# Three-pass retrieval scores, a two-part spread of the inverse sums, and another order of steps in the latent attention

### What is the reference?

```python
def retrieve(inputs, keys, ...):            # second of four stages
    xn = (x - mu) * rsqrt(var + BN_EPS) * gamma + beta
    q = (xn @ w_q.T).reshape(b, n, 2, h, kd).transpose(2, 0, 1, 3, 4)
    sim = einsum('pbnhd,hkpd->pbnhk', q, keys)
    s, i = top_k(sim, k)                     # then 8 pairs of 64, two tables, gelu, softmax

def latent_attention(x, latents, ...):      # third stage, 8 batches of 512 rows
    sim = einsum('bhqd,bhfd->bhqf', q * scale, k)      # f: 64 context rows + 512 rows
    alphas = softmax(sim, axis=-1)
    out = einsum('bhqf,bhfd->bhqd', alphas, v)
    return out.transpose(0, 2, 1, 3).reshape(b, Nz, H * Dh) @ Wout

def ternary_ffn(x, weight):                 # fourth stage
    return einsum('bsi,oi->bso', x, ternary(weight) * scale)
```

### Which lines change?

Retrieval: the scores become three products of `F32R` parts (high and low) in place of one 32-bit product. ScalarE makes the high part of the normalised rows, GpSimd the low part, and the score matrix is split once. Latent stage: the inverse sums are split in a high and a low part that lie at rows 0 and 32 of one tile, and the spread is one `F32R` product per tile. The values are weighed in pieces of chunks (0, 1), (2, 3) and (4). ScalarE copies chunk 3 ahead of the exponentials of its slot. The steps on the inverses, the ternary product, its finish and the turning of the next rows each move by one slot or less. At the end of a batch, the products of the next one stand in another order against the weighing.

```diff
-        score_w = sb("b_score_w", [P, C, 2 * H * K])
+        score_hi = sb("b_score_hi", [P, C, 2 * H * K], F32R)
+        score_lo = sb("b_score_lo", [P, C, 2 * H * K], F32R)
...
+            def split_norm_low(j):
+                pool.wait_ge(xnh_ready.sem, xnh_ready.at(j, 1))
+                pool.tensor_tensor(xn_lo[:, :, :], x_norm[:, :, :], xn_hi[:, :, :].bitcast(F32), ALU.subtract) \
+                    .then_inc(xnl_ready.sem, 1)
+
...
                 if more:
+                    split_norm_low(j + 1)
                     split_low(j + 1)
...
                 if t == 0:
-                    pe.wait_ge(xn_ready.sem, xn_ready.at(j, 1))
+                    pe.wait_ge(xnl_ready.sem, xnl_ready.at(j, 1))
                 pe.wait_ge(topk_read.sem, topk_read.at(j, t + 1 - 1))
                 for a in range(2):
                     for c in range(C):
-                        last = pe.matmul(sim_b[a][:, :], x_norm[:, c, t * P:(t + 1) * P],
-                                         score_w[:, c, a * H * K:(a + 1) * H * K], start=(c == 0), stop=(c == C - 1))
+                        rows, cols = slice(t * P, (t + 1) * P), slice(a * H * K, (a + 1) * H * K)
+                        last = three_pass(pe, sim_b[a][:, :], xn_hi[:, c, rows], xn_lo[:, c, rows],
+                                          score_hi[:, c, cols], score_lo[:, c, cols], c == 0, c == C - 1)
...
                 last.then_inc(xn_ready.sem, 1)
+                act.wait_ge(xn_ready.sem, xn_ready.at(j, 1))
+                act.activation(xn_hi[:, :, :], x_norm[:, :, :], ACT.Copy).then_inc(xnh_ready.sem, 1)
...
-        pair_of = sb("c_pair_of", [2 * T, T, 2, DH])
-        inv_rows = sb("c_inv_rows", [2 * T, P])
+        pair_of = sb("c_pair_of", [PART + 2 * T, T, 2, DH], F32R)
+        inv_rows = sb("c_inv_rows", [PART + 2 * T, P], F32R)
...
-        WEIGH = {(2 * c + 2, 3): (c, 0) for c in range(CH)}
-        for fc in (1, 2, 3):
-            WEIGH.update({(2 * c + 3, fc): (c, fc) for c in range(CH - 1)})
-        WEIGH.update({(2 * c + 4, 0): (c, 4) for c in range(CH - 1)})
-
-        INVERT = {(2, 1): 0, (4, 1): 1, (6, 1): 2}
-        TURN_INV = {(2, 2): 0, (4, 2): 1, (7, 1): 2}
-        COPY_INV = {(2, 3): 0, (4, 3): 1, (7, 2): 2}
+        WEIGH = {(2 * c + 2, 3): (c, (0, 1)) for c in range(CH)}
+        WEIGH.update({(2 * c + 3, 2): (c, (2, 3)) for c in range(CH - 1)})
+        WEIGH.update({(2 * c + 4, 0): (c, (4,)) for c in range(CH - 1)})
+
+        INVERT = {(2, 2): 0, (4, 2): 1, (6, 2): 2}
+        TURN_INV = {(2, 3): 0, (4, 3): 1, (7, 2): 2}
+        COPY_INV = {(3, 0): 0, (5, 0): 1, (7, 3): 2}
         SPREAD = {(3, 0): 0, (5, 0): 1, (7, 3): 2}
         KEEP = {(3, 1): 0, (5, 1): 1}
         SCALE_HEADS = {(4, 1): 0, (6, 1): 1}
+
+        TERNARY, FINISH = {(1, 3): 0, (2, 0): 1}, {(2, 0): 0, (2, 1): 1}
+        TURN_ROWS = {(6, 3): 0, (7, 0): 1}
...
+                        if (hh, t) in TURN_INV:
+                            turn_inverses(j, TURN_INV[hh, t], prev, more)
                         turn_and_weigh(hh, t)
                         if prev and (hh, t) == (1, 0):
                             ternary_rows(j - 1)
-                        if prev and hh == 1 and t >= 2:
-                            ternary_product(j - 1, t - 2)
-                        if (hh, t) in TURN_INV:
-                            turn_inverses(j, TURN_INV[hh, t], prev, more)
+                        if prev and (hh, t) in TERNARY:
+                            ternary_product(j - 1, TERNARY[hh, t])
                         if (hh, t) in SPREAD:
                             spread_inverses(j, SPREAD[hh, t])
-                        if more and hh == 6 and t >= 2:
-                            turn_rows(j + 1, t - 2)
+                        if more and (hh, t) in TURN_ROWS:
+                            turn_rows(j + 1, TURN_ROWS[hh, t])
...
-                weigh_values(j, CH - 1, 1, prev)
+                weigh_values(j, CH - 1, (2, 3), prev)
                 if more:
                     unit(j + 1, 6)
-                weigh_values(j, CH - 1, 2, prev)
+                weigh_values(j, CH - 1, (4,), prev)
                 if more:
-                    unit(j + 1, 7)
-                weigh_values(j, CH - 1, 3, prev)
-                weigh_values(j, CH - 1, 4, prev)
-                if more:
-                    unit(j + 1, 8)
-                    unit(j + 1, 9)
+                    for u in (7, 8, 9):
+                        unit(j + 1, u)
                 out_product(j)
...
+                        take_chunks(j, hh, t, (3,))
                         weigh_probs(j, hh, t)
                         if hh == 0:
                             unit(j, 10 + t)
                         if prev and (hh, t) == (1, 0):
                             split_rows(j - 1)
-                        take_chunks(j, hh, t)
+                        take_chunks(j, hh, t, (1, 2, 4))
                         if (hh, t) in KEEP:
                             keep_inverses(j, KEEP[hh, t])
-                        if more and (hh, t) in ((6, 2), (6, 3)):
-                            take_rows(j + 1, t - 2)
-                        if more and (hh, t) == (7, 0):
+                        if more and (hh, t) in TURN_ROWS:
+                            take_rows(j + 1, TURN_ROWS[hh, t])
+                        if more and (hh, t) == (7, 1):
                             take_rows(j + 1, C)
...
-                dve.tensor_copy(inv_rows[:, :], sum_b[1][0:2 * T, 0:P]).then_inc(inv_rows_kept.sem, 1)
+                dve.tensor_copy(inv_rows[0:2 * T, :], sum_b[1][0:2 * T, 0:P]).then_inc(inv_hi_kept.sem, 1)
+                dve.wait_ge(inv_hi_kept.sem, inv_hi_kept.at(j, c + 1))
+                dve.tensor_tensor(inv_rows[PART:PART + 2 * T, :], sum_b[1][0:2 * T, 0:P], inv_rows[0:2 * T, :].bitcast(F32),
+                                  ALU.subtract).then_inc(inv_rows_kept.sem, 1)
...
-                        if prev and (hh, t) == (1, 3):
-                            finish(j - 1, 0)
-                        if prev and (hh, t) == (2, 0):
-                            finish(j - 1, 1)
+                        if prev and (hh, t) in FINISH:
+                            finish(j - 1, FINISH[hh, t])
...
-                        if more and (hh, t) == (7, 1):
+                        if more and (hh, t) == (7, 2):
                             split_low(j + 1)
```

More of the change, by code:

```diff
@@ L534, in retrieve_experts @@
         x_norm = sb("b_x_norm", [P, C, R])
+        xn_hi, xn_lo = sb("b_xn_hi", [P, C, R], F32R), sb("b_xn_lo", [P, C, R], F32R)
         x_rows = sb("b_x_rows", [P, T, D])
@@ L557, in retrieve_experts @@
         raw_in, xn_ready = sig("b_raw_in", 16), sig("b_xn", 1, 1)
+        xnh_ready, xnl_ready = sig("b_xnh", 1), sig("b_xnl", 1)
         xh_ready, xl_ready = sig("b_xh", 1), sig("b_xl", 1, 1)
@@ L652, in turn @@
                 assert chain.n == (2 * POOL_TILE if more else 0), chain.n
+            split_norm_low(0)
             split_low(0)
@@ L682, in _ @@
                         pe.wait_ge(s_act.sem, 6 + n - 3)
-                        pe.wait_ge(s_dve.sem, n - 3)
+                        pe.wait_ge(s_dve.sem, 2 * C + n - 3)
                     for k in range(4):
@@ L688, in _ @@
             pe.wait_ge(s_act.sem, 6 + n)
-            pe.wait_ge(s_dve.sem, n)
+            pe.wait_ge(s_dve.sem, 2 * C + n)
             def scores(j, t):
                 if t == 0:
-                    pe.wait_ge(xn_ready.sem, xn_ready.at(j, 1))
+                    pe.wait_ge(xnl_ready.sem, xnl_ready.at(j, 1))
                 pe.wait_ge(topk_read.sem, topk_read.at(j, t + 1 - 1))
@@ L778, in _ @@
                     act.wait_ge(s_tr.sem, 2 + 2 * a + c + 1)
-                    act.activation(score_w[:, c, a * H * K:(a + 1) * H * K], bank[2 + 2 * a + c][:, :], ACT.Copy) \
+                    act.activation(score_hi[:, c, a * H * K:(a + 1) * H * K], bank[2 + 2 * a + c][:, :], ACT.Copy) \
                         .then_inc(s_act.sem, 1)
@@ L844, in _ @@
         def _(dve):
+            for a in range(2):
+                for c in range(C):
+                    dve.wait_ge(s_act.sem, 2 + 2 * a + c + 1)
+                    cols = slice(a * H * K, (a + 1) * H * K)
+                    dve.tensor_tensor(score_lo[:, c, cols], bank[2 + 2 * a + c][:, :], score_hi[:, c, cols].bitcast(F32), ALU.subtract) \
+                        .then_inc(s_dve.sem, 1)
             n = 0
@@ L1013, in attend_latents @@
     SCALE = DH ** -0.5
+    PART = 32
     ident, neghalf = cst["ident"], cst["neghalf"]
@@ L1059, in attend_latents @@
         invs = sb("c_invs", [P, H * T])
-        pair_of = sb("c_pair_of", [2 * T, T, 2, DH])
-        inv_rows = sb("c_inv_rows", [2 * T, P])
+        pair_of = sb("c_pair_of", [PART + 2 * T, T, 2, DH], F32R)
+        inv_rows = sb("c_inv_rows", [PART + 2 * T, P], F32R)
         inv_cols = sb("c_inv_cols", [P, N])
+        pair_ones = inv_cols[0:2 * T, :].rearrange("k (t e d) -> k t e d", t=T, e=2)
```

(26 more changed lines are left out.)

### What does the profiler show before the change?

One profiled execution on the slowest core, in us unless ns is written; L12 is line 12 of the kernel. 1 busy time (PEld: TensorE's weight loads), 2 busy tenths in 40 slices (PEclk: granted clock), 3 DMA queues, 4 the chain that ended last, 5 costly groups with the idle time before them and its releaser, 6 DMA issues. The chain is left out here.

```text
span 2214.8 us, 41537 instructions
## 1 busy us (share of the span) xinstructions
PE 2051.6 (93%) x14630; PEld 1672.8 (76%) x14630; DVE 1589.0 (72%) x4704; ACT 819.4 (37%) x1563; POOL 417.6 (19%) x428
## 2 busy tenths in 40 slices
PE   5667899999999999999999997899999999999997
PEld 3445889898988998898989897667666666766575
DVE  5764788888888888888888885666565656656553
ACT  4432221122212221122112220665655556565553
POOL 4423233113321333123311330000000000000000
PEclk9877999999999999999999999899999999999999
DMA  5550000000000000000000001202111010101100
GB/s 163 179 180 25 1 15 15 7 8 15 15 12 3 15 15 15 7 8 15 15 7 8 15 10 54 70 11 58 33 34 47 19 47 28 48 24 51 38 20 10
DMA packets 60437, 75.39 MB, mean 34 GB/s; under 512 B 5024, under 2 KB 47264, under 8 KB 60320
## 3 DMA queue, kind: packets, MB, share of 16 engines
q1 hardware_dynamic: 58144, 70.01, 10.4%
q10 hardware_dynamic: 2176, 4.19, 0.5%
HBM read 40.64 MB, written 16.78 MB: 26 GB/s over the span
## 5 line engine op out<-in xcount | busy, mean ns | idle before, releaser
L744 PE MATMUL b_bank<-key_up,key_rows 128*128 128x256 f32 x2048 | 451.1, 380 | 0.4 <-DVE key_rows L960 0.4
L744 PEld LDWEIGHTS b_bank<-key_up,key_rows 128*128 128x128 f32 x2048 | 388.3, 190 | 65.5 <-issue 14.3
L56 PE MATMUL b_bank<-b_x_hi,b_key_lo 128*128 128x256 f32 x1024 | 291.0, 284 | 10.0 <-ACT key_rows L810 10.0
L1675 DVE TENSOR_REDUCE c_nmax<-c_score 128x1 f32<-128x576 f32 x256 | 191.4, 748 | 140.2 <-PE c_score L1328 139.1
L57 PE MATMUL b_bank<-b_x_lo,b_key_hi 128*128 128x256 f32 x1024 | 286.1, 279 | 0.0
L58 PE MATMUL b_bank<-b_x_hi,b_key_hi 128*128 128x256 f32 x1024 | 286.1, 279 | 0.0
L1554 ACT ACTIVATE c_probs<-c_score,c_nmax 128x576 f32<-128x576 f32 x256 | 189.6, 741 | 232.4 <-DVE c_nmax L1675 193.2
L735 PE MATMUL b_bank<-b_weigh_v,b_hot_u 128*128 128x64 f16 x4096 | 234.3, 247 | 0.2 <-DVE key_rows L960 0.2
L735 PEld LDWEIGHTS b_bank<-b_weigh_v,b_hot_u 128*128 128x128 f16 x4096 | 230.1, 125 | 3.3 <-issue 0.3
L1346 PEld LDWEIGHTS c_turn<-ident,c_probs 128*128 128x128 f32 (+1 forms) x1280 | 140.2, 135 | 116.7 <-issue 71.9
L805 ACT ACTIVATE b_expo<-b_delta 128x64 f32<-128x64 f32 x32 | 8.2, 256 | 591.7 <-DVE b_coords L888 591.7
(11 more groups left out here) (223 smaller groups left out, 3344.7 us busy)
## 6 DMA issues: line engine op xcount, KB each, us to landing
c_q_parts<-c_q_parts SPq DMA_DIRECT2D x64, 256.0 KB, 3.7
a_xa<-in_x_dram SPq DMA_DIRECT2D x8, 512.0 KB, 3.6
a_xr<-in_x_dram SPq DMA_DIRECT2D x8, 512.0 KB, 5.1
key_rows<-in_L_ffn_key_in_dram SPq DMA_DIRECT2D x8, 512.0 KB, 4.9
key_up<-in_L_ffn_key_out_dram SPq DMA_DIRECT2D x8, 512.0 KB, 5.9
x_rows<-a_x SPq DMA_DIRECT2D x8, 512.0 KB, 3.8
x_norm_t<-a_xt ACTq DMA_DIRECT2D x8, 512.0 KB, 2.8
b_x_raw<-x_norm_t SPq DMA_DIRECT2D x16, 256.0 KB, 2.7
```

The lines of the kernel that those rows point to most:

```text
L56: pe.matmul(out, w_lo, x_hi, start=start, stop=False)
L744: last = pe.matmul(up_b[t][:, 0:D], gated[:, v, t * P:(t + 1) * P], key_up[:, v, :], start=(v == 0), stop=(v == NV - 1))
L1675: dve.tensor_reduce(out=nmax[:, k:k + 1], in_=score_v[k % 2], op=ALU.max, axis=AXXY, negate=True).then_inc(max_done.sem, 1)
```

### How long did it take before?

| what | value |
|---|---|
| median of three (lowest, highest) | 2216.79 us (2216.56, 2216.93) |
| profiled execution, time | 2216.49 us |
| its span | 2214.8 us |
| TensorE matmul busy | 2051.6 us, 93% |
| VectorE, ScalarE, GpSimd busy | 1589.0, 819.4, 417.6 us |
| retrieval, 255 to 1280 us | TensorE busy 1025.00, VectorE 871.66, ScalarE 232.54, GpSimd 270.31 us; granted clock 1.00 |
| latent stage, 1721 to 2150 us | TensorE busy 403.48, VectorE 260.14, ScalarE 252.35 us; granted clock 1.00 |

### What happened to the run time?

The edit saved 1.0% of the run time.

The kernel after takes 2194.44 us, the median of four executions (2190.47 to 2195.83), against 2216.86 us before (2216.56 to 2217.31). The ratio is 0.9896, 95% interval 0.9879 to 0.9913: 22 us less. The profiled execution took 2190.47 us, the shortest of its four, with a span of 2188.7 us.

What follows compares the result with a forecast made beforehand. TensorE was taken to bound both the retrieval and the latent stretch. The terms -22 + 6 - 19 - 28 - 9 + 22 summed to -50 us, so 2167 us, range 2140 to 2195.

Steps and rivals of the forecast that it cites:

- The scores of the retrieval: Retrieval: twelve passes replace eight records, 0.68 us less a tile, -22; ScalarE's extra split holds products 0.4 us a block, +6.
- The old waits of the latent stage: Latent stage: waits after ScalarE's copies, for new rows and ternary product mostly go as steps move, -28 us over eight batches.
- The spread: Latent stage: four single-pass products take about 0.55 us instead of 1.15 per spread of the inverses, -19 us over 32.
- Pieces of two chunks: Latent weighing: two pieces fewer per head pair save changes of product kind, -9 us; earlier chunk 1 adds waits, +22.
- The rival of the prediction: Whole kernel near 2237 us: all 45 us of new waits, no cheaper spread, old waits only move; chance of slower 0.05.

### Why was the prediction right or wrong?

The forecast of a faster kernel was right, and its range, 2140 to 2195 us, just held the 2194.4. But it put the gain at 50 us and it was 22. Of the missing 28, about 19 are one term: the waits of the latent stage that moved steps were to remove.

**What made the kernel faster.** Two parts: the three-pass scores of the retrieval, and the cheaper spread together with the new order in the latent stage. With the scores alone the kernel took 2208.0 us against 2217.5, 9.5 less. All of the change except the pieces of two chunks took 2181.2 us, 36 less; so the spread and the order together bring 27 of it. The pieces of two then took 13.3 back, which leaves the measured 2194.4.

**The scores of the retrieval, forecast at -16: right for the stage, 6.5 us too much for the kernel.** TensorE is busy all the time there. The forecast was 0.68 us less a tile and 0.4 us more a block, thus 0.96 a block. The blocks went from 71.93 to 70.99 us, 0.94 less: 0.56 and 0.45 us on the two tiles' scores, 0.27 on the products just ahead of them, and 0.37 given back. From the first scores to the first latent output product, the kernel with the scores alone was 15.6 us shorter. Left out was the start: the first scores now wait 3.87 us for ScalarE's and GpSimd's splitting where they waited 1.87 for the low part of the keys, so 2 us are lost once. Over the whole kernel the scores alone gained 9.5 us. In the profiled executions the first scores start 4.7 us later, these 2 us among them, and one more latent batch has a fall of TensorE's clock, 1.6 us. The rest of the 4.7 has no cause in the change that a trace shows: in five profiled kernels with the old scores this start lies anywhere from 199.0 to 202.1 us.

**The old waits of the latent stage, forecast at -28: this is the step that failed.** The prediction took the waits for the new rows, for the ternary rows' low part and for ScalarE's copies (34.4 us in seven batches) as time that mostly goes when the steps move, and counted no new wait that takes its place. The first two did go, 1.76 and 1.24 us a batch. But the new order alone, with nothing else changed, made a batch only 1.07 us shorter (98.00 to 96.93) and the kernel 9.2 us faster (2208.5 against 2217.7). In five slots (a slot is one head's tile of 128 queries) TensorE now comes to the scores before ScalarE has finished the exponentials of two slots before, and waits about 0.3 us in each, 1.5 in all. The wait for the inverse sums grew from 0.74 to 1.01, and the time between TensorE's starts apart from its waits grew by 0.66, most of it (0.49) right behind the turned inverse sums. The wait for ScalarE's copies fell only from 1.7 to 1.2. So of 3.5 us taken away, 2.4 came back: over eight batches 28 us were forecast and 9 measured. ScalarE's early copy of chunk 3, which looked made for that wait, changed nothing: 2208.3 us without it, 2208.5 with it.

**The spread, forecast at -19: nearly right in size, but only because of the new order.** The spread is the product that lays the inverse sums over the rows. The new products take 2.36 instead of 4.33 us a batch. Put into the old order alone, this gained 1.4 us in all (2216.1 against 2217.5): 1.1 us a batch came back as waits for ScalarE's copies, and in five of six batches TensorE's granted clock fell to its lower level (0.50, 1.2 GHz) after a wait of 1.77 us, at 1.6 us each. In the new order, where that wait does not exist, the same edit shortened the batch by 1.95 us, from 96.93 to 94.98, 15.6 us if all eight batches gain as much (an estimate; 13.6 of it stand in the traces of the last seven). Without the falls of the clock the spread alone would have gained about 5 us (an estimate, eight times the 98.0 - 97.4 of a batch that has none). The prediction added the two parts as if they were independent. One by one the four parts changed the time by -9.5, -1.4, -9.2 and +12.5 us, a sum of -7.6; together they brought -22.4. By these figures most of the 15 us between is the spread.

**Pieces of two chunks, forecast at -9 and +22: right in sum by luck, wrong in place.** Weighing the values in pieces of two chunks instead of one was to save 9 us and to cost 22 in new waits. Taking them out of the full change made it 13.3 us faster, and putting them alone into the kernel before made it 12.5 slower. They save more than forecast: 1.7 us a batch (1.5 alone) and not 1.1. A batch became 1.09 us longer all the same (94.98 to 96.07), because the waits grew by 2.8. The price is not where the prediction looked, at the first weighing piece that has to wait for chunk 1: there 0.54 us is lost once a batch. It lies behind the second piece: the next slot has no weighing, and so TensorE comes too early to the turning (the transposes of the probabilities) of the last chunk, whose bank ScalarE has not emptied. There it waits 0.9 to 1.1 us three times a batch, and the turning's waits grow from 1.2 to 3.5 us.

**The rival of the prediction**, slower at 2237 us, had 45 us of new waits at the early piece, a spread that costs as much as before, and old waits that only move. The first two did not come: the wait there is 0.54 us a batch, 4 us over eight, and the spread takes 2.36 instead of 4.33. The third largely did, with 2.4 of 3.5 us a batch, and it is this part of the rival that the sum of the forecast lacked.

### What carries over to other kernels?

Where one engine is busy and two others are barely ahead of it, a piece of its work is also a delay that lets their results arrive. Before large pieces are joined, look at the slots that are left without any, and at what the next wait there would be for. Price a wait that is to be removed by what lies behind it: the gain ends at the next event for which the engine has to wait. Parts of one change that act on the same chain should be forecast together, since here one part was worth 1.4 us alone, of which falls of the clock explain a part, and about 15 (an estimate) beside another.

### What did the runs show that was not expected?

Behind a single wait of 1.8 us in an otherwise busy stage the granted clock fell to 0.50 for some 3 us, at 1.6 us a fall, but not each time: it did so in one of six batches in the kernel before, two of six with the scores alone, five of six with the spread alone, and in none in the three kernels with the new order and single chunks, where this wait is gone. What decides between the batches was not shown. In the full change one batch of six has it, at the end of the batch behind a wait of 0.97 us. The windows of that place:

```profile
2056.00:2058.00 2.00, 1.03 (x7) 0.56 (x8) 0.20 (x1) 1.90 (x5) 0.00 (x0) 1.00 0.00 0
...
2059.50:2061.50 2.00, 2.00 (x8) 1.71 (x7) 1.16 (x2) 0.28 (x1) 0.00 (x0) 0.50 0.00 0
2061.50:2063.50 2.00, 2.00 (x12) 1.67 (x12) 0.00 (x0) 1.19 (x3) 0.00 (x0) 1.00 0.00 0
```

With the pieces of two alone the same wait stood in every batch and the clock did not fall at all.

The executions of the kernel with the spread alone lie 8.3 us apart, and five falls of the clock are 8 us; that the falls make up this spread of times is likely, but only one execution of each kernel was profiled, and it was not shown.
